# Gated cross-attention with feed-forward on 8 cores: first values in quarters, bias loaded on all partitions, group 2 keys first, crossed products last

## The edit

V0 is loaded in four pieces instead of two, and TensorE takes three of them ahead of the transposes of xn. The bias is loaded by one DMA onto all 128 partitions, late in the stream, and POOL multiplies it with its gate; the product with ones is gone. In group 2 K2 is loaded and multiplied ahead of Q2, the products of Q2 and V2 are interleaved with attention and transposes in another order, and VectorE makes both remainders of V2 and Q3. In the feed-forward the CROSS products of the first pair come behind HIGH and LOW of both halves, and VectorE finishes the second half of y ahead of the split of the first.

```diff
-        units += [("K", g), ("Q", g)] if g == 1 else [("Q", g), ("K", g)]
+        units += [("K", g), ("Q", g)] if g <= 2 else [("Q", g), ("K", g)]
...
-    return 4 if unit in (("K", 0), *FINE) else 2 if INDEX[unit] < 12 else 1
+    return 4 if unit in (("K", 0), ("V", 0), *FINE) else 2 if INDEX[unit] < 12 else 1
...
-            if unit in (("V", 1), ("O", 0), ("Q", 2), ("V", LAST)):
+            if unit in (("V", 1), ("O", 0), ("Q", 2), ("V", 2), ("Q", 3), ("V", LAST)):
                 return False
... SyncE
+                if unit == ("Q", LAST):
+                    sp.dma_start(bias_row[:, :], ffn_bias.partition_broadcast(P)).then_inc(bias_landed, 16)
-                if kind == "K" and g >= 1:
+                if unit == ("V", 2) or kind == "K" and g in (1, *range(3, G)):
                     load_pos(g)
... TensorE
-                if g == 2:
+                if g == 2 and parts[0] == 0:
...
-            def feed_forward(half, pair):
+            def feed_forward(half, pair, products=(HIGH, LOW, CROSS)):
...
-            pe.wait_ge(bias_landed, 16)
-            pe.wait_ge(ones_set, 2)
-            nc.tensor.matmul(out_bank[:, :], ones_row[:, :], bias_in[:, :], start=True, stop=True).then_inc(
-                bias_spread, 1)
-            project_first_values([0, 1])
+            project_first_values([0, 1, 2])
             pe.wait_ge(table_landed, 16)
             pe.wait_ge(xn_ready, 1)
             turn(turn_bank, chunks(xn), x_turned)
-            project_first_values([2, 3])
+            project_first_values([3])
...
-            for g in range(2, LAST):
+            project_keys(2)
+            turn_probs(1)
+            project_queries(2, [0, 1])
+            attend(1)
+            project_queries(2, [2, 3])
+            project_values(2, [0, 1])
+            turn_queries(2)
+            project_values(2, [2, 3])
+            scores(2)
+            project_out(1)
+
+            for g in range(3, LAST):
...
-            feed_forward(0, 0)
+            feed_forward(0, 0, (HIGH, LOW))
+            feed_forward(1, 0, (HIGH,))
             turn_rows(1)
-            feed_forward(1, 0)
+            feed_forward(1, 0, (LOW,))
+            feed_forward(0, 0, (CROSS,))
+            feed_forward(1, 0, (CROSS,))
             feed_forward(0, 1)
             feed_forward(1, 1)
... ScalarE
-            act.dma_start(bias_in[:, :], ffn_bias).then_inc(bias_landed, 16)
...
-            act.wait_ge(bias_spread, 1)
-            act.wait_ge(tanh_ready, 1)
-            nc.scalar.activation(bias_row[:, :], out_bank[:, :], ACT.Identity,
-                                 scale=tanhs[:, 1:2]).then_inc(gated_bias_ready, 1)
...
-            round_unit(("Q", 2))
             exps(1)
             copy_values(1)
+            round_unit(("Q", 2))
             for g in range(2, LAST):
-                if g <= LATE:
+                if g == 2:
+                    copy_keys(g)
+                    round_unit(("V", g), [0])
+                    attention_hi(g - 1)
+                    round_unit(("V", g), [1])
+                    copy_queries(g)
+                    round_unit(("O", g - 1))
+                elif g <= LATE:
... VectorE
             bias_scores(1)
+            normalize_probs(1)
             vector_lo(("Q", 2), 0)
+            copy_turned_probs(1)
             vector_lo(("Q", 2), 1)
-            normalize_probs(1)
             for g in range(2, LAST):
-                if g <= LATE:
+                if g == 2:
+                    vector_lo(("V", g), 0)
+                    attention_lo(g - 1)
+                    vector_lo(("V", g), 1)
+                    copy_turned_queries(g)
+                    vector_lo(("O", g - 1), 0)
+                    vector_lo(("O", g - 1), 1)
+                    vector_lo(("Q", g + 1), 0)
+                    bias_scores(g)
+                    vector_lo(("Q", g + 1), 1)
+                    normalize_probs(g)
+                elif g <= LATE:
...
+            bias_rows(0)
+            finish_rows(1)
             split_rows(0)
-            finish_rows(1)
             row_stats(1)
...
             split_rows(1)
-            bias_rows(0)
             bias_rows(1)
... POOL
-                    pool_lo(("V", g), 1)
-                    pool_lo(("Q", g + 1), 1)
+                    if g > 2:
+                        pool_lo(("V", g), 1)
+                        pool_lo(("Q", g + 1), 1)
...
+            pool.wait_ge(bias_landed, 16)
+            nc.gpsimd.tensor_tensor(bias_row[:, :], bias_row[:, :], tanhs[:, 1:2].to_broadcast([P, D]),
+                                    ALU.mult).then_inc(gated_bias_ready, 1)
```

More of the change, by code:

```diff
@@ L74, in build_program @@
     stream = given("weights", [len(UNITS), P * 4 * N])
-    ffn_bias = given("ffn_bias", [1, D])
+    ffn_bias = given("ffn_bias", [D])
     table_in = given("identity_mask_ln_gates_scale", [P, TABLE])
@@ L137, in build_program @@
         result = h
-        bias_in = sb("bias_in", [1, D])
-        ones_row = sb("ones_row", [1, P])
         bias_row = sb("bias_row", [P, D])
@@ L162, in build_program @@
         table_landed = sem("table_landed")
-        bias_spread = sem("bias_spread")
         bias_landed = sem("bias_landed")
@@ L361, in project_out @@
             def project_out(g, parts=range(C)):
-                if g == 0:
-                    pe.wait_ge(gated_bias_ready, 1)
                 for c in parts:
@@ L436, in feed_forward @@
                 pe.wait_ge(yT_hi_ready, pair + 1)
-                for n, (a, b) in enumerate(((0, w_hi), (0, w_lo), (1, w_hi))):
-                    if n == 2:
+                for n in products:
+                    a, b = ((0, w_hi), (0, w_lo), (1, w_hi))[n]
+                    if n == CROSS:
                         pe.wait_ge(yT_ready, pair + 1)
@@ L442, in feed_forward @@
                                                 b[:, NTH[F] % SPLIT_SLOTS, c, columns],
-                                                start=c == 0 and n == 0, stop=c == C - 1 and n == 2)
-                if pair == 1:
+                                                start=c == 0 and n == HIGH, stop=c == C - 1 and n == CROSS)
+                if pair == 1 and products[-1] == CROSS:
                     last.then_inc(ffn_done, 1)
@@ L765, in _ @@
             nc.vector.memset(ones_col[:, :], 1.0).then_inc(ones_set, 1)
-            nc.vector.memset(ones_row[:, :], 1.0).then_inc(ones_set, 1)
             nc.vector.memset(masked_scores[:, :, P:P + 1], LEAST_MAX).then_inc(bound_set, 1)
@@ L960 @@
             np.asarray(L0_xattn_position_bias).reshape(G, HG, P, P).transpose(0, 2, 1, 3)),
-        "ffn_bias": np.asarray(L0_ffn_bias).reshape(1, D),
+        "ffn_bias": np.asarray(L0_ffn_bias),
     }
```

## The computation

```python
h = layernorm(x)
xn = rmsnorm(h, ln_weight)
q, k, v = xn @ w_q.T, ctx @ w_k.T, ctx @ w_v.T          # [128, 32*128]
score = softmax(where(mask, q @ k.T + position_bias, -inf))   # per head
x = x + tanh(g_xattn) * (h + (score @ v) @ w_out.T)
x = x + tanh(g_ffn) * (layernorm(x) @ (ffn_weight * scale).T + ffn_bias)
```

## Where the time went without the edit

| what | value |
|---|---|
| time, median of 3 runs | 142.24 us |
| lowest and highest | 141.52 and 158.09 us |
| the profiled execution: its own time | 141.07 us |
| its span, slowest core | 139.5 us (cores 138.3 to 139.5) |
| PE (TensorE) busy | 131.7 us, 94% |
| DVE (VectorE) busy | 84.8 us, 61% |
| ACT (ScalarE) busy | 84.8 us, 61% |
| POOL (GpSimd) busy | 53.4 us, 38% |
| one `w_hi` rounding on ACT, L524, mean | 975 ns |
| one `w_lo` remainder on DVE, L669, mean | 1,202 ns |
| one `w_lo` remainder on POOL, L896, mean | 2,706 ns |

### Profiler output for the unedited kernel

One profiled execution on the slowest core, in us unless ns is written; L12 is line 12 of the kernel. 1 busy time (PEld: TensorE's weight loads), 2 busy tenths in 40 slices (PEclk: granted clock), 3 DMA queues, 4 the chain that ended last, 5 costly groups with the idle time before them and its releaser, 6 DMA issues.

```text
span 139.5 us, 2833 instructions; the slowest of 8 cores (138.3 to 139.5 us)
## 1 busy us (share of the span) xinstructions
PE 131.7 (94%) x823; PEld 112.1 (80%) x823; DVE 84.8 (61%) x147; ACT 84.8 (61%) x176; POOL 53.4 (38%) x29
## 2 busy tenths in 40 slices
PE   4988999999799999999999999999999999999990
PEld 1375599988589988998899888988898889877980
DVE  1045213499937593549345849894656758995582
ACT  0412260779734956777675949664989499789310
POOL 0000033000044247242906099999391640238400
PEclk9999999999999999999999999999999999999999
DMA  2999999999999999999999999999999994000002
GB/s 69 231 288 341 298 333 334 338 331 345 321 301 288 346 333 344 324 338 355 336 341 335 349 345 352 334 326 350 357 334 314 318 315 179 7 0 0 0 2 75
DMA packets 9233, 37.76 MB, mean 271 GB/s; under 512 B 1025, under 2 KB 1409, under 8 KB 6530
## 3 DMA queue, kind: packets, MB, share of 16 engines
q1 hardware_dynamic: 8784, 36.97, 79.4%
q10 hardware_dynamic: 434, 0.61, 1.8%
HBM read 37.31 MB, written 0.26 MB: 269 GB/s over the span
## 4 chain that ended last, share of the span: by engine, by line
PE 80%; DMA 6%; ACT 5%; issue 4%; DVE 1%; SPq 1%; DVEq 1%; ACTq 0%
PE k_bank L315 19%; DMA raw<-weights 6%; PE q_bank L315 5%; PE v_bank L341 4%; PE v_bank L340 4%; PE v_bank L338 4%; PE score_bank L396 4%; PE attn_bank L406 4%; PE q_bank L338 4%; PE q_bank L340 4%; PE q_bank L341 4%; ACT w_hi L524 3%; PE out_bank L341 3%; PE out_bank L338 3%; PE out_bank L340 3%
## 5 line engine op out<-in xcount | busy, mean ns | idle before, releaser
L896 POOL TENSOR_TENSOR w_lo<-raw,w_hi 128x1024 fp32r<-128x1024 f32 x15 | 40.5, 2706 | 40.3 <-ACT w_hi L524 32.3
L669 DVE TENSOR_TENSOR w_lo<-raw,w_hi 128x1024 fp32r<-128x1024 f32 (+1 forms) x31 | 36.3, 1202 | 10.5 <-ACT w_hi L524 10.5
L524 ACT ACTIVATE w_hi<-raw 128x1024 fp32r<-128x1024 f32 (+1 forms) x46 | 42.3, 975 | 0.3 <-DMA raw<-weights 0.3
L315 PE MATMUL k_bank<-ctx_f,raw 128*128 128x128 f32 x256 | 31.7, 276 | 1.0 <-DMA raw<-weights 1.0
L315 PEld LDWEIGHTS k_bank<-ctx_f,raw 128*128 128x128 f32 x256 | 30.4, 192 | 2.3 <-issue 1.7
L902 POOL TENSOR_TENSOR masked_pos<-pos,mask_add 128x512 f32<-128x512 f32 x8 | 10.5, 1306 | 36.3 <-DMA pos<-pos_bias 36.3
L549 ACT ACTIVATE probs<-masked_scores,neg_max 128x129 f32<-128x129 f32 x32 | 12.5, 393 | 18.5 <-DVE neg_max L693 18.5
L338 PE MATMUL v_bank<-w_hi,ctxT_hi 128*128 128x512 f32 x28 | 12.1, 433 | 0.0
L338 PE MATMUL out_bank<-w_hi,attnT_hi 128*128 128x512 f32 x28 | 11.3, 405 | 0.0
L341 PE MATMUL v_bank<-w_hi,ctxT_lo 128*128 128x512 f32 x28 | 11.1, 397 | 0.0
L341 PE MATMUL out_bank<-w_hi,attnT_lo 128*128 128x512 f32 x28 | 11.1, 397 | 0.0
(11 more groups left out here) (120 smaller groups left out, 198.0 us busy)
## 6 DMA issues: line engine op xcount, KB each, us to landing
raw<-weights SPq DMA_DIRECT2D x21, 1024.0 KB, 19.6
raw<-weights SPq DMA_DIRECT2D x18, 512.0 KB, 14.8
raw<-weights SPq DMA_DIRECT2D x12, 256.0 KB, 13.6
pos<-pos_bias SPq DMA_DIRECT2D x8, 256.0 KB, 17.6
ctx_f<-ctx_T ACTq DMA_DIRECT2D x1, 256.0 KB, 5.6
x_sb<-x ACTq DMA_DIRECT2D x1, 256.0 KB, 7.2
out<-h SPq DMA_DIRECT2D x2, 128.0 KB, 1.8
ident_table<-tity_mask_ln_gates_scale ACTq DMA_DIRECT2D x1, 84.0 KB, 8.0
```

Of the source, the lines that this page charges most:

```text
L315: end = nc.tensor.matmul(bank[:, n * P:(n + 1) * P], raw[:, INDEX[unit] % RAW_SLOTS, n, c * P:(c + 1) * P], tokens[:, c, :], start=c == 0, ...
L524: nc.scalar.activation(hi, landed_f32, ACT.Copy).then_inc(hi_pieces, 1)
L669: nc.vector.tensor_tensor(lo, landed_f32, hi.bitcast(F32), ALU.subtract).then_inc(lo_vector, 1)
L896: nc.gpsimd.tensor_tensor(lo, landed_f32, hi.bitcast(F32), ALU.subtract).then_inc(lo_pool, 1)
```

## Timing with the edit

The edit cost 0.88% of the run time.

The kernel became slower: the ratio of its time to that of the kernel before is 1.0088, 95% interval 1.0056 to 1.012, about 1.25 us. Ten of the 21 executions of the changed kernel, at 155 us and more with cores of one die at a lower granted clock, and the profiled one are left out of the ratio, as are their like of the kernel before; the median of the rest is about 142.8 us, and before about 141.7. The median of all 21 runs of the kernel before is 142.36 us. The profiled execution of the changed kernel took 144.43 us, span 142.9 us.

A forecast was written before the change was run, and what follows sets the result against it. From about 11.2 us on TensorE was taken as the limit, at 94% of the span. Savings of 0.2 to 0.3, 0.75 and 0.4 us, summed as 1.1 to 1.2 off about 142.0, gave 140.9 us, range 139.7 to 142.0.

The forecast's parts named there:

- runs in its idle time: On POOL: gating the bias falls in POOL's idle time; no cost was given for it.
- Removing the product: On TensorE in the opening: dropping the 1.12 us one-row bias product keeps only 0.2 to 0.3 us.
- The gap ahead of Q2: In group 2 on TensorE: K2 fills the 0.90 us gap, a new 0.8 us gap opens, Q3 begins 0.75 us earlier.
- VectorE alone on V2 and Q3 should just keep pace: In groups 2 and 3: VectorE, taking the 2.4 us halves of V2 and Q3 from POOL, just keeps up.
- The tail: At the end: second half's y goes first, crossed products wait for nothing; second transposes and the end come 0.4 us earlier.
- The strongest way to the other side: Group 2: VectorE delays scores and Q3 by more than all savings, about 143 us; slower by over 2% had chance 0.03.
- the 1.1 us of the sum: Whole kernel: the savings together, 1.1 to 1.2 us off a base of about 142.0.

## Looking back

### Why the prediction was wrong

The main cause of the slowdown is the load of the feed-forward's bias onto 128 partitions between Q7 and K7 in the stream of weights. Added alone to the kernel before, it made it slower by 0.62% (0.17 to 1.07%); moved behind the last weights in the changed kernel, with POOL's gating of it moved back too, it turned the ratio to the kernel before from 1.0088 to 0.9951. The forecast was 140.9 us (139.7 to 142.0) from a base of about 142.0, faster; the changed kernel took about 142.8 us, slower. Point by point:

- **The step that failed: the bias load was counted as free.** The prediction priced only POOL's gating of the bias ("runs in its idle time") and gave the DMA no term at all. The load is 256 KB, but all of its 128 reads are of one 2 KB row. K7, next in the queue, landed 5.3 us behind Q7 instead of 3.4; with 128 different rows at the same place it was 4.1, with the load behind the last weights 3.3. From 101 to 109 us the DMA rate of core 0 fell from 336 to 232 GB/s with the engines fully busy (the mean of the cores from 325 to 263); with different rows it was 313 on core 0. Everything queued behind was late: on core 0, O6 made ScalarE wait 1.43 us, the copy of K7 stood behind that, and TensorE waited 1.5 us for the copy. On the other undisturbed cores the wait for O6 was 0 to 1.18 us. The stretch from Q7 to O6 grew from 12.59 to 13.61 us on average; with the load moved to the end it was 12.62. The Trainium skill, DMA: Bandwidth & Descriptors, § Queues, rings and completion order, says that each DMA engine consumes descriptors in ring order; the trace agrees, in that K7, V7 and O6 pay for a load issued ahead of them.
- **"Runs in its idle time" was also wrong about POOL.** The gating takes 1.49 us on core 0, and the masking of group 7, which now waits for its data, runs there from 113.14 instead of 110.75 us. Both lie over VectorE's remainders of the last output weights, which took 4.36 us instead of 2.83; on other cores VectorE's division of the probabilities was stretched instead, from 0.69 to 1.46 us and more. POOL idle is not the same as free: the question is what VectorE does at that time. With different rows and the same place, where the rate was good, Q7 to O6 still took 13.33 us: 0.74 of the 1.02 us stayed, with this overlap and the 256 KB themselves. The two were not separated; with the load alone, and no gating on POOL, the stretch took 13.45 us.
- **Removing the product, 0.2 to 0.3 us kept: right that little lasts, nothing is kept.** The one-row product that spread the bias took 1.12 us of TensorE. Without it V0 starts a microsecond earlier, but V1's second quarter is rounded at 28.41 us instead of 28.32, and O0 starts at 33.48 us before and after. With the product put back and the load gone the ratio is 0.9936, no worse than the 0.9951 with the load last.
- **The gap ahead of Q2: right up to Q3, then given back.** With K2 multiplied first, the forecast was that Q3 starts 0.75 us earlier. O0 to Q3 shrank by 0.54 us, and a new gap of 0.31 us opened ahead of Q2, where 0.8 had been forecast. TensorE came there later than forecast, at 41.17 us on core 1 and not 40.4, because the sum held K2 but not the 0.60 us for turning the probabilities. But Q3 to O2 grew by 0.81 us. "VectorE alone on V2 and Q3 should just keep pace" failed in part: Q3's second half waited 0.36 us for its remainder, made behind the scores of group 2. Part of the 0.81 us is a difference between profiled executions: the kernel before with the load alone, which has the same instructions up to Q7, took 12.17 us there instead of 11.88. With group 2 put back as it was, this stretch was 0.3 to 0.6 us shorter and O0 to Q3 0.4 to 0.7 us longer. The meeting point is V3: on average ScalarE starts to round it at 56.48 us instead of 56.11 (56.55 with the load alone), and in every kernel O2 starts 7.5 to 7.8 us behind that. On all seven undisturbed cores ScalarE waits there for V3 to land (0.2 to 1.2 us), so time won ahead of it meets the stream again. With group 2 as before and the bias last the ratio was 0.9962 against 0.9951.
- **The tail, 0.4 us: right, and somewhat more.** O6 to the last `result` went from 12.60 to 12.02 us, by the reordered y and crossed products. It was not run alone; with the same tail it was 12.24 us where POOL gates the bias behind O6's remainder, and 11.71 us where POOL does not gate it at all.
- **The strongest way to the other side was misnamed.** The prediction put slower down to VectorE holding up group 2. That costs about what it gains, within the intervals; the slowdown came from a transfer.

Without the load's place the mechanism would have given 0.9951 of the time before, about 0.7 us less, inside the stated range but with a smaller gain than the 1.1 us of the sum. One thing stays partly open: the move of the load changed the ratio by 1.4% (about 1.9 us, with some 0.5% of uncertainty), while the mean core's profile shows 1.0 us in group 7. Two things account for some of it. The two ratios come from different series of runs, and the kernel before itself had a median of 141.7 us in the first and 142.2 in the second; in plain medians the move is worth 142.8 to 141.5, that is 1.3 us. And the time is that of the slowest of eight cores, while the loss in group 7 spread from 0.3 to 1.9 us over the cores. The changed kernel was not run again beside the others.

### What to carry to other kernels

A small load put into the middle of a stream that the rest of the run lives on has a price of its own, by its place and by how it reads its source: look at what is queued behind it and which in-order engine will wait for that first. Put data that is needed at the end behind the last item of the stream, or spread it from one read on the chip. Before an idle engine is given work, look at what its neighbour on the same memory does in that stretch; and a gap closed ahead of a stage whose data arrives just in time is only kept if the data arrives earlier too.

### What the runs showed of the hardware

- Reading one 2 KB row 128 times is slow. In the trace of the changed kernel the 2 KB packets of this stretch (101 to 109 us) take 216 ns on average over all cores, with those of the position bias mixed in; with 128 different rows they take 106 ns, and in the kernel before 113 ns. With the load alone added it is 272 ns. The next weight unit lands 5.3 to 5.8 us behind the one ahead of the load, with different rows 4.1, without the load 3.4. All eight cores issue the load at about the same time; whether one core alone would see it was not tried.
- In core 3 of the profiled execution after the change, TensorE stood idle 1.99 us ahead of V0, waiting for its data; the granted clock then was 0.67 from 14 to 16 us and 0.50 (the lower of its two levels, 1.2 GHz) from 16 to 18 us, and V0's first six matmuls took 4.51 us instead of 2.74. The length of the wait does not tell it: a core that waited 1.90 us at the same point, with group 2 put back, kept the full clock, and one that waited 1.51 us, with the bias last and group 2 put back, did not (4.43 us for the six). Executions with such a core occur with the kernel before as well, so this is not used as a cause.
- VectorE's subtractions of two SBUF inputs, 0.71 us each without POOL beside them (2.83 us for four), took 1.09 us each beside two POOL instructions (4.36 us for four). Its product of two SBUF inputs of the same size took 0.69 us without and 1.46 to 1.60 us with POOL beside it. ScalarE's roundings in the same stretch kept their 1.0 us.
